# Merged value-output weights of layer 1 made beside the last head pair, and tokens loaded first, in a two-layer transformer kernel

## The edit

The sixteen units and the bias of the merged weights become units of the last head pair, with Wv of layer 1 in ring slots and Wo in two halves in the place of buffers that are free by then; the units are spilled to HBM and loaded back as WVO before the values of layer 1. The mixed bias moves there as well. Output weights of layer 0 are loaded in quarters. K1 follows directly on the projection; XN1, X1b, K1's weights and others get new places, and K1's weights are loaded once the first block's residual is done. The transposed tokens lie in HBM in blocks of 512 tokens, and a reload is four transfers. At the start all token tiles are issued ahead of the constants, epscol and the identity come on ScalarE's queue, the value weights in two halves, the ring is filled only after sixteen value units, and the first four tiles' values are made half by half. The mixing weights are broadcast by a DMA in place of a product.

```diff
-AUX_LAST = {18: ("bo", 0)}
+AUX_LAST = {0: ("bm", 0), 7: ("bo", 0)}
+for _n, _j in enumerate((14, 15, 16, 17, 24, 25, 26, 27, 34, 35, 36, 37, 44, 45, 46, 47)):
+    AUX_LAST[_j] = ("wv", _n)
+AUX_LAST.update({48: ("vb", 0), 49: ("vb", 1)})
...
+            if kind == "wv":
+                if i % 2 == 0:
+                    loads.append((kind, i // 2, 0))
+                    free_at.append(n + 1)
+                load_of[hp, j] = len(loads) - 1
...
+    BS8 = ar.place("BS8", [8, D], F32, 165 * KB)
+    BVOB = ar.place("BVOB", [128, D], F32, 173 * KB)
+    WOH = [ar.place("WOHa", [128, EC, 512], BF16, 129 * KB),
+           ar.place("WOHb", [128, EC, 512], BF16, 113 * KB)]
+    WVS = ar.place("WVS", [128, 4, 512], BF16, 199 * KB)
+    BVR = ar.place("BVR", [128, EC, 128], BF16, 203 * KB)
...
+    XN1 = ar.place("XN1", [128, EC, T], BF16, 65 * KB)
+    WK1 = [ar.place("WK1a", [128, 4, D], BF16, 113 * KB),
+           ar.place("WK1b", [128, 4, D], BF16, 129 * KB)]
...
+    V_ORDER = ([(n, h) for h in range(2) for n in range(4)]
+               + [(n, h) for n in range(4, TTILES) for h in range(2)])
+    TURN_AT = {0: 1, 1: 2, 2: 3, 7: 4}
+    for n in range(4, TTILES - 1):
+        TURN_AT[2 * n] = n + 1
...
-        for t in range(3):
+        for t in range(4):
             e.dma_start(out=XL[:, t, :], in_=x_d[ts(t, 128), :]).then_inc(d_xl[t], 16)
-        for dst, key in ((ident, "ident_bf"), (ones, "ones_bf"),
-                         (tri2, "tri2_bf"), (nsel, "nsel_bf"),
+        for t in range(4, TTILES):
+            e.wait_ge(nrm0, t - 3)
+            e.dma_start(out=XL[:, t % 4, :], in_=x_d[ts(t, 128), :]
+                        ).then_inc(d_xl[t % 4], 16)
...
         def load_x1(n):
-            e.dma_start(out=X1[n % 2][:], in_=fm(xT_d)[:, :, ts(n, 512)]
-                        ).then_inc(d_x1[n % 2], 16)
+            for q in range(4):
+                e.dma_start(out=X1[n % 2][:, 2 * q:2 * q + 2, :],
+                            in_=xT_d[n, :, 2 * q:2 * q + 2, :]).then_inc(d_x1[n % 2], 16)
+
+        def merged_spill(n):
+            half, dc = n % 2, n // 2
+            e.wait_ge(f_ev, UNIT["wv", HP, n] + 1)
+            e.dma_start(out=wvo_d[:, dc, ts(half, 512)], in_=WVS[:, n % 4, :]
+                        ).then_inc(d_wvs[n % 4], 16)
...
             if s == 141:
                 e.wait_ge(f_mm, LAST_XN + 1)
                 load_x1(0)
-                e.wait_ge(d_wpark, 16 * 16)
+            if s == 146:
+                e.wait_ge(f_ev, UNIT["bm", HP, 0] + 1)
                 for i4 in range(4):
                     e.wait_ge(d_gsp[i4], 16 * 4)
                 load_g(0)
-            if s == NG - 1:
+            if s == NG:
                 gate_spill(pending)
+                merged_spill(merged.pop(0))
                 e.wait_ge(f_mm, NUNITS)
                 load_x1(1)
-                load_g(1)
-                e.wait_ge(pv_mm, NG)
-                e.dma_start(out=BO1[:], in_=bo1_d).then_inc(d_bo1, 16)
                 for i4 in range(4):
                     e.wait_ge(d_gsp[i4], 16 * 8)
+                load_g(1)
...
+            if n == 2:
+                for i in range(4):
+                    e.wait_ge(d_wvs[i], 16 * 4)
+                e.dma_start(out=WVO[:], in_=wvo_d).then_inc(d_wvo, 16)
...
-        for c in range(EC):
-            e.dma_start(out=WV0[:, c, :], in_=Wv0_d[:, c, :]).then_inc(d_wv0, 16)
-        for l in range(RING):
-            ring_load(l)
+        for half in range(2):
+            e.dma_start(out=WV0[:, :, ts(half, 512)], in_=Wv0_d[:, :, ts(half, 512)]
+                        ).then_inc(d_wv0[half], 16)
         for hp in range(HP):
             op = e.memset(VX[:, hp, :, :, 64:66], 1.0)
         op.then_inc(vones, 1)
-        e.wait_ge(d_const, 16 * 13)
-        hp, wo0 = 0, False
+        e.wait_ge(v_mm, 16)
+        for l in range(RING):
+            ring_load(l)
...
+        def merge_load(i):
+            if i < 4:
+                e.wait_ge(f_mm, LAST_XN + 1)
+                e.dma_start(out=WO0[:, 2 * i:2 * i + 2, :], in_=Wo0_d[:, 2 * i:2 * i + 2, :]
+                            ).then_inc(d_wo0, 16)
+            elif i < 6:
+                e.wait_ge(f_ev, UNIT["k", HP - 1, 3] + 1)
+                c = 4 * (i - 4)
+                e.dma_start(out=WOH[0][:, c:c + 4, :], in_=Wo1_d[0, :, c:c + 4, :]
+                            ).then_inc(d_woh[0], 16)
+            else:
+                e.wait_ge(s_mm, 20 * (HP - 1))
+                c = 4 * (i - 6)
+                e.dma_start(out=WOH[1][:, c:c + 4, :], in_=Wo1_d[1, :, c:c + 4, :]
+                            ).then_inc(d_woh[1], 16)
...
         e.wait_ge(f_mm, NUNITS)
-        e.dma_start(out=WV1T[:], in_=w1(Wv1T_d)).then_inc(d_w1v, 16)
-        e.dma_start(out=WO1[:], in_=w1(Wo1_d)).then_inc(d_w1o, 16)
+        e.wait_ge(x1d, 8)
+        for h in range(2):
+            e.dma_start(out=WK1[h][:], in_=w1(Wk1_d)[:, 4 * h:4 * h + 4, :]
+                        ).then_inc(d_w1k, 16)
         for n in range(4):
-            if n == 3:
-                e.wait_ge(y_n, 4 * HP)
-                e.wait_ge(d_ev, 24)
-                e.dma_start(out=WK1[:], in_=w1(Wk1_d)).then_inc(d_w1k, 16)
...
+        def merged(hp, j, i):
+            n = UNIT["wv", HP, i]
+            W = weights(hp, j)
+            t.wait_ge(d_woh[i % 2], 32)
+            bank_for(n)
+            for c in range(EC):
+                mm = t.matmul(FB(n), W[:, c, :], WOH[i % 2][:, c, :], start=(c == 0),
+                              stop=(c == EC - 1))
+            mm.then_inc(f_mm, 1)
...
-        t.wait_ge(d_const, 16 * 13)
-        t.matmul(BK(7, 0, 8), ones8[0:1, :], w8sb[0:1, :], start=True, stop=True
-                 ).then_inc(w8_mm, 1)
+        t.wait_ge(d_first, 32)
         turn(0)
-        t.wait_ge(d_wv0, 16 * EC)
+        for u in range(32):
+            if u in TURN_AT:
+                turn(TURN_AT[u])
+            if u == 0 or u == 4:
+                t.wait_ge(d_wv0[u // 4], 16)
+            values(u)
         t.wait_ge(vones, 1)
-        for n in range(TTILES):
-            if n + 1 < TTILES:
-                turn(n + 1)
-            values(n)
+        t.wait_ge(d_const, 16 * 11)
...
-        def wvo_unit(w):
-            dc, half = w // 2, w % 2
-            t.wait_ge(*((d_ev, 29 + w) if w < 4 else (wvo_ev, w - 3)))
-            for j in range(EC):
-                mm = t.matmul(BK(w % 4), WV1T[:, j, ts(dc, 128)], WO1[:, j, ts(half, 512)],
-                              start=(j == 0), stop=(j == EC - 1))
-            mm.then_inc(wvo_mm, 1)
-
-        t.wait_ge(d_w1v, 16)
-        t.wait_ge(d_w1o, 16)
-        for w in range(16):
-            wvo_unit(w)
-            if w < 3:
-                norm_sums(29 + w)
-        t.wait_ge(bvr, 1)
-        t.wait_ge(d_bo1, 16)
-        t.wait_ge(l_var, 3)
-        for b in range(2):
-            for j in range(EC):
-                t.matmul(BK(4 + b), BVR[:, j, :], WO1[:, j, ts(b, 512)],
-                         start=(j == 0), stop=False)
-            t.matmul(BK(4 + b), ones8[0:1, :], BO1[0:1, ts(b, 512)],
-                     start=False, stop=True).then_inc(bvo_mm, 1)
-
         def k1_block(n):
             t.wait_ge(l_xn, 6 * (n + 1))
             t.wait_ge(l_xp, 2 * (n + 1))
             for oc in range(EC):
                 u = n * EC + oc
-                t.wait_ge(*((wvo_ev, 13 + u) if u < 4 else (k1_ev, u - 3)))
+                t.wait_ge(*((d_ev, 29 + u) if u < 4 else (k1_ev, u - 3)))
                 for j in range(EC):
-                    mm = t.matmul(BK(u % 4), WK1[:, j, ts(oc, 128)], XN1[:, j, ts(n, 512)],
+                    mm = t.matmul(BK(u % 4), WK1[j // 4][:, j % 4, ts(oc, 128)], XN1[:, j, ts(n, 512)],
                                   start=(j == 0), stop=(j == EC - 1))
                 mm.then_inc(k1_mm, 1)
+                if u < 3:
+                    norm_sums(29 + u)
...
+            elif kind == "wv":
+                n = UNIT["wv", HP, i]
+                v.wait_ge(f_mm, n + 1)
+                if i >= 4:
+                    v.wait_ge(d_wvs[i % 4], 16 * (i // 4))
+                v.tensor_copy(WVS[:, i % 4, :], FB(n)).then_inc(f_ev, 1)
...
+        s.dma_start(out=epscol[:], in_=consts_dram["epscol"]).then_inc(d_first, 16)
+        s.dma_start(out=ident[:], in_=consts_dram["ident_bf"]).then_inc(d_first, 16)
+        s.wait_ge(d_first, 32)
...
-        moments(3)
-        roots(3)
-
-
-        for w in range(16):
-            s.wait_ge(wvo_mm, w + 1)
-            if w == 8:
-                s.wait_ge(l_xn, 24)
-                s.wait_ge(l_xp, 8)
-            s.copy(WVO[:, w // 2, ts(w % 2, 512)], BK(w % 4)).then_inc(wvo_ev, 1)
-        for b in range(2):
-            s.wait_ge(bvo_mm, b + 1)
-            s.copy(BVOB[:, ts(b, 512)], BK(4 + b)).then_inc(bvo_ev, 1)
-        s.wait_ge(d_park, 64)
+
+
+        s.wait_ge(d_park[0], 32)
         for u in range(32):
             n, oc = u // EC, u % EC
             s.wait_ge(k1_mm, u + 1)
```

(191 more changed lines are left out.)

74 lines of the change are left out of this document (28 added, 46 removed).

## The program it belongs to

```python
# layer 0: causal attention of 16 heads with rotary factors, times a feed-forward gate
xn = layernorm(x)
s = attn0(xn)                       # softmax(q k^T / 8, causal) v, then Wo
g = silu(ffn0(xn))                  # (silu(xn wg^T) * (xn wu^T)) wd^T, int32 weights / 127
x = x + s * g
# layer 1: distance attention, times a mix of 8 selected linear adapters
xn = layernorm(x)
q, k, v = xn @ Wq + bq, xn @ Wk + bk, xn @ Wv + bv
dist = |q|^2 + |k|^2 - 2 q k^T
s = softmax(exp(-dist)) @ v @ Wo + bo
g = silu(sum_k w[k] * (Wsel[k] xn + bsel[k]))
x = x + s * g
```

## The kernel as it stood

| | |
|---|---|
| time, median of 3 runs | 1618.1 us (1616.73 to 1826.45) |
| profiled execution | 1620.89 us, span of its slowest core 1619.4 us |
| spans of the eight cores | 1603.4 to 1619.4 us, mean granted clock 0.982 to 0.986 |
| TensorE busy | 1494.7 us, 92% |
| VectorE, ScalarE, GpSimd busy | 690.6, 656.8, 161.2 us |
| DMA moved | 154.12 MB, mean 95 GB/s |
| chain that ended last | TensorE 77%, DMA 11%, VectorE 4% |

### One profiled run, no edit

How to read it: one execution, slowest core, us unless ns; L and a number is a source line. 1 busy time by engine, 2 the same in 40 slices (tenths; PEclk the granted TensorE clock), 3 DMA queues, 4 the chain that set the end, 5 groups by cost and what they waited for, 6 DMA issues and landing times.

```text
span 1619.4 us, 22397 instructions; the slowest of 8 cores (1603.4 to 1619.4 us)
## 1 busy us (share of the span) xinstructions
PE 1494.7 (92%) x7382; PEld 651.8 (40%) x7382; DVE 690.6 (43%) x1201; ACT 656.8 (41%) x919; POOL 161.2 (10%) x241
## 2 busy tenths in 40 slices
PE   0999999999999999999999897468999999999998
PEld 0544444444443344444444343123454444444443
DVE  1634555546334355554552123556123001455545
ACT  0532454554444445545544452334320333533330
POOL 2001011010110100101101000336000000000000
PEclk9999999999999999999999998889999999999999
DMA  9423455555465655555554518535300000122222
GB/s 163 140 79 65 102 121 109 118 111 114 99 140 122 128 111 114 113 110 110 119 104 89 145 40 185 185 134 147 63 1 1 1 1 11 43 72 66 69 75 85
DMA packets 86899, 154.12 MB, mean 95 GB/s; under 512 B 18611, under 2 KB 24891, under 8 KB 85380
## 3 DMA queue, kind: packets, MB, share of 16 engines
q0 software_dynamic: 28496, 54.54, 22.0%
q1 hardware_dynamic: 58292, 98.15, 19.7%
HBM read 183.85 MB, written 23.33 MB: 128 GB/s over the span
## 4 chain that ended last, share of the span: by engine, by line
PE 77%; DMA 11%; DVE 4%; issue 3%; ACT 2%; SPq 2%; POOL 1%; DVEq 0%; ACTq 0%; POOLq 0%
PE PS L673 19%; PE PS L683 9%; PE PS L906 7%; PE PS L870 6%; PE PS L727 6%; PE PS L635 5%; PE PS L710 4%; PE PS L844 4%; PE PS L614 4%; PE PS L815 3%; PE PS L854 3%; PE PS L880 3%; DMA sums<-YS 3%; DMA recs<-rc 2%; DMA sc<-sums 2%
## 5 line engine op out<-in xcount | busy, mean ns | idle before, releaser
L1242 ACT ACTIVATE ET<-PS,negB 128x1024 bf16<-128x1024 f32 (+1 forms) x320 | 312.1, 1027 | 272.0 <-PE PS L710 272.0
L673 PE MATMUL PS<-XN,WR 128*128 128x512 bf16 x1536 | 360.4, 379 | 7.5 <-DVE H L988 2.8
L673 PEld LDWEIGHTS PS<-XN,WR 128*128 128x128 bf16 x1536 | 142.4, 98 | 194.0 <-issue 40.2
L683 PE MATMUL PS<-H,WR 128*128 128x512 bf16 x768 | 182.0, 381 | 1.3 <-DVE mx L969 0.8
L727 PE MATMUL PS<-ET,VX 128*65 128x512 bf16 (+3 forms) x640 | 144.3, 348 | 7.6 <-DVE ET L1019 7.5
L1231 ACT ACTIVATE TH<-PS 128x512 f32<-128x512 f32 x128 | 76.4, 598 | 162.4 <-PE PS L673 103.6
L635 PE MATMUL PS<-XN,WR 128*128 128x512 bf16 x512 | 119.2, 379 | 3.6 <-DVE nm L961 2.8
L984 DVE SCALAR_TENSOR_TENSOR PB<-TH,PS 128x512 bf16<-128x512 f32 x96 | 65.9, 687 | 120.9 <-ACT TH L1231 120.9
L870 PE MATMUL PS<-Q,K 128*128 128x512 bf16 x512 | 114.7, 379 | 1.6 <-ACT ET L1343 1.6
L906 PE MATMUL PS<-ET,VO 128*128 128x512 bf16 x512 | 114.6, 379 | 0.0
L683 PEld LDWEIGHTS PS<-H,WR 128*128 128x128 bf16 x768 | 71.0, 98 | 97.4 <-issue 21.7
(11 more groups left out here) (121 smaller groups left out, 1482.6 us busy)
## 6 DMA issues: line engine op xcount, KB each, us to landing
WLAND<-WselT SPq DMA_DIRECT2D x128, 256.0 KB, 3.7
WR<-wgb POOLq DMA_DIRECT2D x48, 256.0 KB, 4.0
WR<-wub POOLq DMA_DIRECT2D x48, 256.0 KB, 3.9
WR<-wdb POOLq DMA_DIRECT2D x48, 256.0 KB, 5.1
XL<-x SPq DMA_DIRECT2D x16, 512.0 KB, 3.8
RB<-recs SPq DMA_DIRECT2D x64, 128.0 KB, 3.6
X<-x1park SPq DMA_DIRECT2D x32, 256.0 KB, 3.5
outT<-X SPq DMA_DIRECT2D x32, 256.0 KB, 3.0
```

The source lines that it names most:

```text
L673: mm = t.matmul(FB(n), W[:, k, :], XN[:, k, ds(hf * 1024 + b * 512, 512)], start=(k == 0), stop=(k == EC - 1))
L683: mm = t.matmul(FB(n), W[:, k, :], H[:, hc, ts(b, 512)], start=(hc == 0), stop=(hc == HCH - 1))
L1242: s.activation(ET[:, g % 2, a, :, c0:512], PS3[:, 2 * a:2 * a + 2, c0:512], AF.Exp, bias=negB[:, 2 * hp + a:2 * hp + a + 1], scale=0.125). ...
```

## Expected

TensorE was taken to bound the kernel, so only its gaps count. The terms, 1618 - 20 - 3 - 9 - 6 + 3, were summed to about 1582 us; the forecast was 1581 us, range 1564 to 1602.

## Measured

Change in run time: -2.2%.

The changed kernel takes 1583.59 us (median of 4 runs) against 1618.22 us of the kernel before on the same chip; the ratio is 0.9782 with a 95% interval of 0.9769 to 0.9796. The profiled execution's slowest core has a span of 1581.7 us, before 1619.4 us. Comparisons here leave disturbed runs out, so ratios are quoted rather than medians.

A forecast was written before the change was run, and what follows sets the result against it.

The forecast's parts named there:

- two largest terms: Minus 20 us at the front of the kernel, and minus 9 us for the gate block in the projection.
- the start: Front of the kernel: tokens first, ring held back, half of the value weights asked for; 20 us less.
- the output projection: TensorE's waits for squares there shrink, as two large weight loads beside the gate block are gone; minus 9 us.
- waits in the head pairs: Last head pair: the 7.5 us wait for the mask may halve with output weights in quarters; minus 3 us.
- the end of the projection: A 4.7 us copy wait goes and the bias needs fewer products, minus 6; squares behind an uncovered layer-norm, plus 3.
- The mis-sized step: Projection: VectorE idled 10.27 us for the gate block beside two large weight loads, now gone; priced at minus 9 us.
- The step that failed: Front of the kernel: 1 MB of weights and up to 2 MB of tokens at 176 GB/s take about 17 us.
- The wait for the mask: Last head pair: a 7.5 us wait of TensorE that may halve, as output weights come in quarters; minus 3 us.
- Moving the products: Sixteen merged units, some 30 us, go from behind the projection into a head pair with hardly a gap; worth nothing.
- The uncovered layer-norm: After the projection: the squares of K1 stand behind the last layer-norm; plus 3 us, 20 in the slower case.
- The waits for the third and fourth block's tokens: Projection: token reloads, 14.7 us the longest wait, keep their order, since layer-norm must free the buffer first.
- The way to a slower kernel: Last head pair's loads bring a 7.5 us wait at each of four query blocks; layer-norm costs 20; about 1635 us.

## Review

### Why the prediction was right, with two sizes off

The time and its side were right: 1581 us forecast (the sum as written gives 1583), 1583.6 measured, ratio 0.9782. Its two largest terms were off by about 10 and 7 us, one too high and one too low, and that they nearly cancelled is luck. On the median core the start gained 10 us where 20 were forecast, the output projection 16 where 9 were, waits in the head pairs 7 where 3 were, and the end of the projection 6 where 3 were. With 1 us in the rest that makes 40 us in place of 35. The slowest core sets the time, and in the profiled execution it waited 8.2 us in the last head pair, where the others waited 3.3 at most; the time fell by 35 us.

**The largest gain was the output projection, and its main cause is the order of transfers.** The forecast took 9 us off because the gate block would come sooner without two weight loads beside it. From first to last product the projection shrank by 16.3 us (125.0 to 108.7, median of the cores), nearly all in its first block: VectorE's first product for the second block came 32.3 to 35.3 us after the first product of the projection before, and 18.1 us after. The mechanism was half right: the loads did it, but by their place in line more than by their bytes. In the kernel before, the two 2 MB loads of Wv and Wo were issued 1.5 us ahead of the reload of tokens, with the gate block behind it, and the reload took 27.3 us. When nothing but that order was swapped in the kernel before, by issuing the loads 3.9 us later, the reload took 15.7 us, the projection 113.2 us, and the kernel ran at a ratio of 0.9941, 9.5 us faster. Holding the loads back for the whole first block gave no more: 0.9947. And with two such loads put back into the changed kernel, where the reload goes first, its projection took 112.4 and 114.3 us. So of the 16.3 us about 12 are the order and about 4 the bytes. The layout of the reloads has no part that shows: with the old one the changed kernel ran at 0.9765.

The mis-sized step was to price the loads by the 10.27 us that VectorE idled for the gate block. The same transfers also delayed the last gate spill, the store of the gate to HBM from which the gate blocks are loaded back, and for it ScalarE and then TensorE waited in the kernel before:

```profile
982.38 0.62 ACT L1298 CAST X1BF<-X1a 128x512 bf16<-128x512 f32 x1 [8.00 <-DMA gpark<-GT]
...
983.78 0.38 PE L766 MATMUL PS<-X1BF,ones 128*128 128x512 bf16 x1 [3.87 <-ACT X1SQ L1299]
...
984.21 3.54 PE L777 MATMUL PS<-Y,WO 128*128 128x512 bf16 x8
```

Behind this wait of 3.87 us the granted clock was 0.57 (984 to 988 us), near the lower of its two levels, 1.2 GHz, and eight products took 3.54 us in place of 1.89; behind the wait for the gate block it was 0.64 (1008 to 1013 us).

How a lead of 1.5 us comes to cost 11.6 us shows in the packets. Behind the loads, the reload had moved nothing 6 us after its issue, and from 982 to 1000 us its queue and theirs took 937 and 936 packets. Ahead of them it moved 1.41 of its 2.10 MB in the 4.7 us after their issue, before their first packet. The Trainium skill says in "DMA: Bandwidth & Descriptors", section on queues, rings and completion order, that each DMA engine goes round the queues it has work for, packet by packet. The equal counts agree with that. Why the queue that comes second moves its first packet nearly 5 us after its issue, and the first one after 1 to 2.5 us, stays open.

**The start gained 10 us, not 20.** The step that failed: "1 MB of weights and up to 2 MB of tokens at that rate take about 17 us". The rate held (184 GB/s between 10 and 20 us), the amounts and the weights' share did not. Eight token tiles, 4 MB, were issued in the first 30 us, not four, since VectorE freed buffers meanwhile. And halving the value weights by columns made 1 KB packets: the same 2.10 MB took 19.4 us of all DMA engines, and 12.9 us when the halves lay contiguous. Beside tokens in packets of some 4 KB, and with both queues taking turns, the weights got 0.24 of 1.09 MB between 8 and 14 us; contiguous, they got 0.74 of 1.22 MB. So the first value product came at 28.7 us, and the second half of the weights landed only at 40 us on the slowest core. But curing one alone did not help: with contiguous halves TensorE waited for tokens instead (23.5 us in place of 14.1) and the ratio was 0.9777; with later tokens held back the values ended 3.8 us later. It looks as if the start is bound by everything that the first products need, tokens and weights together; no run cured both, so that is not shown.

**Moving the products bought nothing by itself, as forecast.** About 33 us of products left the stretch behind the projection and entered a full head pair, which grew by 26.1 us. The difference is 7 us where 3 were forecast, and TensorE's idle time there fell as much, from 14.9 to 8.0 us. The wait for the mask, which was to halve, went almost wholly (4.0 to 8.7 us before over the eight cores, 0.2 at most after), against a new wait for a gate unit of 0.5 to 3.3 us on seven cores and 8.2 us on the slowest; that is about 4 of the 7 us. That the merged units, or the output weights in quarters, took these waits away is read from the traces and was not isolated by a run.

**The end of the projection** was forecast at 6 us less and 3 more. The stretch up to K1 fell by 43.6 us and K1's stretch grew by 4.8; 33 us of products left the two, which makes some 6 us less beyond them where 3 were forecast. The uncovered layer-norm cost less than feared: TensorE waited 1.4 us for the squares of K1, where 3 were put. The waits for the third and fourth block's tokens stayed, as forecast: 13.6 us the longest, before 14.7.

The way to a slower kernel, softmax sums delayed by the extra loads in the last head pair at each of four query blocks, came about in full once, on the slowest core: VectorE waited 13.2 us for a transfer of the sums, and a merged unit of TensorE 8.2 us behind it. On the other seven cores that wait was 0.5 to 3.3 us. Ring weights stopped TensorE nowhere.

### What to carry to other kernels

Look at what stands ahead of the transfer that the critical engine waits for, down to a microsecond: a large load for a later stage that is issued just ahead of it on another queue can cost several times its lead (1.5 us ahead cost 11.6 us here), and issuing it just behind gave all that holding it back longer did. That order alone, one wait in the kernel before, was worth 9.5 us. When a start is bound by DMA, add up all bytes that the first products need and all that the freed buffers call for meanwhile, and look at the packet size that a split makes: queues that took turns packet by packet gave the one with small packets few bytes. Moving work between two full stretches of the bounding engine is worth only the waits that it fills or takes away.

### What the runs showed that was not expected

A reload of 2 MB took 8.3 us with nothing large beside it, 15.7 us with 4 MB of casting loads issued 2.3 us behind it, and 27.3 us with the same loads 1.5 us ahead of it (core 7; over the eight cores 8.2 to 11.3, 10.3 to 15.7 and 25.2 to 28.7 us). Once both queues were at work they moved equal numbers of packets; what the order changed was which queue's first packet came nearly 5 us after its issue, and which one's after 1 to 2.5 us. A casting load of 1 MB cost half as much again of the DMA engines in 1 KB packets as in packets of some 7 KB (2.10 MB in 2080 or in 288 packets: 19.4 or 12.9 us).
